# An image stage with a three-pass packed second query product and weight splits moved from VectorE to GpSimd

### Which function is being tuned?

```python
h = tokens(x, W, b, class_token, pos_embed)              # 16 x 197 x 192
h = concatenate([h, txt], axis=1)                        # 16 x 325 x 192
y = layernorm(h); q, k, v = split(y @ W_qkv + b_qkv)
h = h + einsum(einsum(q, k) / sqrt(192) * M, v)          # M: 0.99 ** (i - j), lower triangle
y = layernorm(h)
sig = sigmoid(y @ Wg.T); six highest of sig + e_bias; w = 2.5 * sig / sum of the six
routed = sum over chosen experts e, up to 192 rows each: w * (silu(y @ Wg_e) * (y @ Wu_e)) @ Wd_e
shared = silu(y @ Wsg) * (y @ Wsu) @ Wsd
out = h + routed + shared
```

### Which lines change?

Query part B: hi and lo columns of the combined matrix now lie side by side in one tile (qk), so that one matmul of 128 columns gives the hi product in rows 0 to 63 of the bank and the lo product in rows 64 to 127. Part B has three passes in place of five. The two halves are then added: ScalarE copies the lower half to a new tile (qB_sum), VectorE adds the upper half to it, and ScalarE and VectorE take qB_hi and qB_lo from that tile. The low parts of the shared expert's weights (s_lo, s_dn) are made on GpSimd instead of VectorE, at the end of its step; the 32 rows of s_dl stay on VectorE, after the loop. VectorE's order in a step changes: the experts' highest values, then query part A's low part and part B's sum, then the rest of the choice; the choice and the token rows change places, the reciprocals of the weights' sums come before the second norm's low parts, and the count of full slots is last. On TensorE the first third of the scores now comes before the running counts.

```diff
@@ -719,7 +724,24 @@
                     pool.tensor_tensor(p_lo[:, :, :], patches[:, :, 128:128 + REST], p_hi[:, :, :].bitcast(F32),
                                        ALU.subtract).then_inc(p_split, 1)
 
-                def step(n):
+                def shared_lo(half, i):
+                    pool.wait_ge(s_hi_set, i + 1 + half * PIECES)
+                    cols = bass.ds(i * PIECE, PIECE)
+                    pool.tensor_tensor(s_lo[:, half, cols], raw_s[:, cols], s_hi[:, half, cols].bitcast(F32),
+                                      ALU.subtract).then_inc(s_lo_set, 1)
+
+                def shared_down_lo(i):
+                    pool.wait_ge(sd_hi_set, i + 1)
+                    rows = bass.ds(i * 2, 2)
+                    pool.tensor_tensor(s_dn[:, rows, D:2 * D], raw_sd[:, rows, :], s_dn[:, rows, 0:D].bitcast(F32),
+                                       ALU.subtract).then_inc(sd_lo_set, 1)
+
+                def shared_end_lo():
+                    pool.wait_ge(sd_hi_set, FM // 2 + 1)
+                    pool.tensor_tensor(s_dn[:, FM - 1, D:2 * D], raw_sd[:, FM - 1, :], s_dn[:, FM - 1, 0:D].bitcast(F32),
+                                       ALU.subtract).then_inc(sd_lo_set, 1)
+
+                def step(n, shared=None):
                     begun = isinstance(n, int) and n == 0
                     if begun:
                         text_rows(n + 2)
@@ -730,13 +752,20 @@
                         if not begun:
                             text_rows(n + 2)
                         rstd_pool(pool, n1, n + 2)
+                    if shared is not None:
+                        shared()
 
                 for n in range(2):
                     rstd_pool(pool, n1, n)
                 step(0)
                 step(1)
-                with pool.Fori(2, B - 2) as i:
-                    step(i)
+                with pool.Fori(2, SPLIT_AT[0]) as i:
+                    step(i, lambda: shared_lo(0, i - 2))
+                with pool.Fori(SPLIT_AT[0], SPLIT_AT[1]) as i:
+                    step(i, lambda: shared_down_lo(i - SPLIT_AT[0]))
+                step(SPLIT_AT[1], shared_end_lo)
+                with pool.Fori(SPLIT_AT[1] + 1, B - 2) as i:
+                    step(i, lambda: shared_lo(1, i - (SPLIT_AT[1] + 1)))
                 step(B - 2)
                 step(B - 1)
 
...
@@ -841,8 +870,10 @@
                     act.wait_ge(qk_mm, 2 * n + 1)
                     act.activation(qA_hi[:, :], qA_ps, ACT.Copy).then_inc(q_hi_ready, 1)
                     act.wait_ge(qk_mm, 2 * n + 2)
-                    act.activation(qB_hi[0:DB, :], qB_ps, ACT.Copy)
-                    act.activation(qB_hi[DB:128, :], qB_ps, ACT.Copy).then_inc(q_hi_ready, 1)
+                    act.activation(qB_sum[DB:128, :], qB_ps[DB:128, :], ACT.Copy).then_inc(qB_half, 1)
+                    act.wait_ge(qB_ready, n + 1)
+                    act.activation(qB_hi[0:DB, :], qB_sum[DB:128, :], ACT.Copy)
+                    act.activation(qB_hi[DB:128, :], qB_sum[DB:128, :], ACT.Copy).then_inc(q_hi_ready, 1)
 
                 def values(n):
                     act.wait_ge(v_mm, n + 1)
...
@@ -1173,14 +1204,17 @@
                 def query(n):
                     pe.wait_ge(y1_A_split, n + 1)
                     wait(pe, sc_ready, 3 * n)
-                    for ps, cols in ((qA_ps, slice(0, 128)), (qB_ps, slice(128, MC))):
-                        passes = ((n1["hiA"], qv_hi[:, 0, cols]), (n1["hiA"], qv_lo[:, 0, cols]), (n1["loA"], qv_hi[:, 0, cols]),
-                                  (n1["st"], qv_hi[:, 1, cols]), (n1["st"], qv_lo[:, 1, cols]))
-                        for i, (x, w) in enumerate(passes):
-                            if i == 3 and ps is qA_ps:
-                                pe.wait_ge(n1["s_lo"], n + 1)
-                            mm = pe.matmul(ps, w, x[:, :], start=i == 0, stop=i == 4)
-                        mm.then_inc(qk_mm, 1)
+                    passes = ((n1["hiA"], qk[:, 0, 0:128]), (n1["hiA"], qk[:, 0, 256:2 * MC]), (n1["loA"], qk[:, 0, 0:128]),
+                              (n1["st"], qk[:, 1, 0:128]), (n1["st"], qk[:, 1, 256:2 * MC]))
+                    for i, (x, w) in enumerate(passes):
+                        if i == 3:
+                            pe.wait_ge(n1["s_lo"], n + 1)
+                        mm = pe.matmul(qA_ps, w, x[:, :], start=i == 0, stop=i == 4)
+                    mm.then_inc(qk_mm, 1)
+
+                    pe.matmul(qB_ps[:, :], qk[:, 0, 128:256], n1["hiA"][:, :], start=True, stop=False)
+                    pe.matmul(qB_ps[0:DB, :], qk[:, 0, 128:MC], n1["loA"][:, :], start=False, stop=False)
+                    pe.matmul(qB_ps[:, :], qk[:, 1, 128:256], n1["st"][:, :], start=False, stop=True).then_inc(qk_mm, 1)
 
                 def value(n):
                     wait(pe, h1_ready, n)
...
+                                           [v_lo[:, h, :] for h in range(2)])
                     mm.then_inc(v_mm, 1)
 
-                def score(n):
-                    pe.wait_ge(q_lo_ready, 2 * n + 2)
+                def score(n, parts=range(3)):
+                    if 0 in parts:
+                        pe.wait_ge(q_lo_ready, 2 * n + 2)
                     passes = ((n1["hiA"], qA_hi), (n1["hiA"], qA_lo), (n1["loA"], qA_hi), (n1["st"], qB_hi), (n1["st"], qB_lo))
-                    for t in range(3):
+                    for t in parts:
                         r, o = TL[t], t * 128
                         for i, (x, q) in enumerate(passes):
                             mm = pe.matmul(sc_ps[t][0:r, :], x[:, o:o + r], q[:, o:SP], start=i == 0, stop=i == 4)
...
@@ -1243,10 +1278,12 @@
                         tokens(n + 2, 1)
                     if more:
                         value(n + 1)
+                    if more:
+                        score(n + 1, [0])
                     if not isinstance(n, int) or n > 0:
                         running_counts(n - 1)
                     if more:
-                        score(n + 1)
+                        score(n + 1, [1, 2])
                     turn(n2, n)
                     if more:
                         attend(n + 1)
...
@@ -1603,16 +1641,24 @@
                     dve.wait_ge(q_hi_ready, 2 * n + 1)
                     dve.tensor_tensor(qA_lo[:, :], qA_ps, qA_hi[:, :].bitcast(F32), ALU.subtract).then_inc(q_lo_ready, 1)
 
+                def query_sum(n):
+                    dve.wait_ge(qB_half, n + 1)
+                    dve.tensor_tensor(qB_sum[DB:128, :], qB_ps[0:DB, :], qB_sum[DB:128, :], ALU.add).then_inc(qB_ready, 1)
+
                 def query_lo_B(n):
                     dve.wait_ge(q_hi_ready, 2 * n + 2)
-                    dve.tensor_tensor(qB_lo[0:DB, :], qB_ps, qB_hi[0:DB, :].bitcast(F32), ALU.subtract).then_inc(q_lo_ready, 1)
+                    dve.tensor_tensor(qB_lo[0:DB, :], qB_sum[DB:128, :], qB_hi[DB:128, :].bitcast(F32),
+                                      ALU.subtract).then_inc(q_lo_ready, 1)
+
...
@@ -1682,28 +1734,34 @@
                     aggr(n2, n)
                     if behind:
                         choices(n - 1)
-                        best_of(n - 1)
-                    else:
-                        token_rows(n + 2)
-                        token_stats(n + 2)
+                        highest_of(n - 1)
                     if more:
                         query_lo_A(n + 1)
+                        query_sum(n + 1)
+                    if not behind:
+                        token_rows(n + 2)
                     if behind:
-                        chosen_of(n - 1)
-                        if ahead:
-                            token_rows(n + 2)
+                        left_of(n - 1)
                     if more:
                         query_lo_B(n + 1)
                     if ahead and behind:
+                        token_rows(n + 2)
+                    if behind:
+                        chosen_of(n - 1)
+                    if ahead:
                         token_stats(n + 2)
+                    if more:
+                        decay_of(n + 1, 0)
                     if behind:
                         chosen_weights(n - 1)
                     if more:
-                        decay(n + 1)
+                        decay_of(n + 1, 1)
+                        decay_of(n + 1, 2)
+                    if behind:
+                        weight_sums(n - 1)
                     split_lo(n)
                     if behind:
                         count_full(n - 1)
-                        weight_sums(n - 1)
                     if shared is not None:
                         shared()
 
...
@@ -1713,16 +1771,18 @@
                 dve.wait_ge(wv_in, 16)
                 dve.tensor_tensor(raw_v, raw_v, last_v, ALU.subtract).then_inc(v_raw_set, 1)
                 dve.wait_ge(v_hi_set, 1)
-                dve.tensor_tensor(qv_lo[:, :, MC:MC + D], raw_v, qv_hi[:, :, MC:MC + D].bitcast(F32), ALU.subtract)
```

(55 more changed lines are left out.)

### What did one profiled run look like?

How to read it: one execution, slowest core, us unless ns; L and a number is a source line. 1 busy time by engine, 2 the same in 40 slices (tenths; PEclk the granted TensorE clock), 3 DMA queues, 4 the chain that set the end, 5 groups by cost and what they waited for, 6 DMA issues and landing times.

```text
span 652.4 us, 17464 instructions
## 1 busy us (share of the span) xinstructions
PE 639.1 (98%) x4877; PEld 618.1 (95%) x4878; DVE 505.6 (77%) x1553; ACT 377.5 (58%) x893; POOL 223.6 (34%) x326
## 2 busy tenths in 40 slices
PE   7999999999999999999999999999999999999997
PEld 7999999999999888889999999999999999999997
DVE  2568888888888888767878787878787878787863
ACT  1467676767766676535555555646464646464643
POOL 3233323333243210220343434343434343434340
PEclk9999999999999999999999999999999999999999
DMA  8356444555543333613454454545363635454452
GB/s 238 119 175 191 150 151 146 150 163 167 160 137 120 98 109 80 145 41 79 105 121 108 108 120 94 132 94 128 81 130 78 142 79 130 98 113 115 107 121 54
DMA packets 75044, 79.54 MB, mean 122 GB/s; under 512 B 6489, under 2 KB 66793, under 8 KB 75018
## 3 DMA queue, kind: packets, MB, share of 16 engines
q1 hardware_dynamic: 61498, 64.55, 33.4%
q0 software_dynamic: 11760, 12.31, 12.6%
q10 hardware_dynamic: 1760, 2.39, 1.2%
HBM read 51.91 MB, written 19.32 MB: 109 GB/s over the span
## 4 chain that ended last, share of the span: by engine, by line
PE 87%; DVE 5%; DMA 3%; issue 2%; ACT 1%; POOL 1%; ACTq 0%; DVEq 0%; POOLq 0%; SPq 0%
PE bank L1355 24%; PE bank L1320 12%; PE bank L1372 7%; PE bank L1131 6%; PE bank L1152 5%; PE bank L1212 4%; PE bank L1201 4%; PE bank L1373 3%; PE bank L1182 3%; PE bank L1334 2%; PE bank L1335 2%; PE bank L1336 2%; PE bank L1167 1%; PE bank L1170 1%; DMA base<-c_base 1%
## 5 line engine op out<-in xcount | busy, mean ns | idle before, releaser
L1859 DVE TENSOR_TENSOR s_inter<-s_gate,bank 128x384 f32<-128x384 f32 (+1 forms) x112 | 60.2, 539 | 43.4 <-PE bank L1355 35.0
L1372 PE MATMUL bank<-s_dn,s_in_hi 128*128 128x384 f32 (+1 forms) x287 | 87.6, 367 | 1.0 <-DVE s_in_lo L1867 1.0
L968 ACT ACTIVATE s_gate<-bank 128x384 f32<-128x384 f32 (+1 forms) x112 | 53.3, 477 | 58.1 <-PE bank L1355 58.1
L764 POOL DMA_INDIRECT result<-y_rows,put_idx x40 | 66.5, 1662 | 54.9 <-DVE y_rows L1846 39.3
L1355 PE MATMUL bank<-all_hiA,s_hi 128*128 (+4 forms) x210 | 73.8, 351 | 1.4 <-DVE s_inter L1859 1.3
L1373 PE MATMUL bank<-s_dn,s_in_lo 128*128 128x192 f32 (+1 forms) x287 | 72.1, 251 | 0.0
L1355 PE MATMUL bank<-all_B,s_hi 128*128 (+4 forms) x210 | 70.2, 334 | 0.0
L1355 PE MATMUL bank<-all_B,s_lo 128*128 (+4 forms) x210 | 70.2, 334 | 0.0
L1355 PE MATMUL bank<-all_loA,s_hi 128*128 (+4 forms) x210 | 70.0, 333 | 0.0
L1355 PE MATMUL bank<-all_hiA,s_lo 128*128 (+4 forms) x210 | 69.8, 332 | 0.0
L960 ACT ACTIVATE gate<-bank 116x192 f32<-116x192 f32 x80 | 26.5, 331 | 66.7 <-PE bank L1320 66.4
(11 more groups left out here) (242 smaller groups left out, 2116.7 us busy)
## 6 DMA issues: line engine op xcount, KB each, us to landing
raw_gu<-wgu SPq DMA_DIRECT2D x22, 464.0 KB, 3.7
raw_gu<-wgu SPq DMA_DIRECT2D x44, 232.0 KB, 4.9
patches<-xp SPq DMA_DIRECT2D x14, 588.0 KB, 4.4
down_w<-wdn SPq DMA_DIRECT2D x22, 348.0 KB
result<-s_rows POOLq DMA_DIRECT2D x12, 288.0 KB, 7.0
result<-h SPq DMA_DIRECT2D x16, 192.0 KB
yw_rows<-y SPq DMA_DIRECT2D x16, 192.0 KB
all_hiA<-y_hiA SPq DMA_DIRECT2D x16, 162.5 KB, 2.6
```

Source lines behind the costliest of these rows:

```text
L764: pool.indirect_dma_start(acc[:, :], bass.IndirectOffsetOnAxis(ap=put_idx[:, h:h + 1], axis=0), y_rows[:, h, :], None, compute_op=ALU.add) ...
L968: act.activation(s_gate[m % 2][0:r, 0:width], up_banks(m, alone)[0][0:r, 0:width], ACT.Silu).then_inc(s_gate_ready, 1)
L1372: pe.matmul(bank[0:r, 0:2 * D], s_in_hi[:, m, rows], s_dn[:, m, :], start=m == 0, stop=False)
L1859: dve.tensor_tensor(s_inter[m % 2][0:r, 0:width], s_gate[m % 2][0:r, 0:width], up, ALU.mult).then_inc(s_inter_ready, 1)
```

### What were the times without the change?

| | |
|---|---|
| median of 3 runs | 654.76 us (654.29 to 655.06) |
| profiled execution | 654.27 us, its span 652.4 us |
| granted TensorE clock over the span | 0.997 |
| busy, whole span | PE 639.1 us (98%), DVE 505.6 us (77%), ACT 377.5 us (58%), POOL 223.6 us (34%) |
| busy, 108 to 121 us (inside the images stage) | PE 13.00, DVE 11.46, ACT 8.82, POOL 4.56 of 13.00 us |

### What happened to the run time?

Change in run time: +2.0%.

The changed kernel takes 668.15 us (666.27 to 670.53), the kernel before 654.91 us beside it: a ratio of 1.0203 (1.0185 to 1.0221), slower by 13 us. The profiled execution took 666.78 us, its span is 665.0 us, 12.6 us over that of before.

A forecast was written before the change was run, and what follows sets the result against it. TensorE, busy throughout the images stage, was taken as the bound, with VectorE's chain to the logits limiting any saving. 2.8 us gained less 1.0 us at the ends gave 1.8 us: 653.0 us, from 650.6 to 655.0.

The forecast's parts named there:

- The passes: Query part B on TensorE: two matmul passes removed, starts 0.15 us apart, 0.30 us per step, 4.8 us over 16 images at most.
- The caution that a matmul taken out counts only as far as VectorE moves up: Images stage: TensorE's one regular wait is at the logits, 0.28 us each, so VectorE's chain there must move up too.
- The slack: VectorE's wait for ScalarE between the two norms' splits, 0.78 us per step, nearly used up by sum and reciprocals.
- The sum per step: Images stage: of 0.30 us saved, 0.2 us expected to survive in each of some 14 steps, 2.8 us.
- The ends: First and last image: the new round trip has little to hide behind; 1 us given back for both.
- The splits: Shared weights' low parts leave VectorE, giving 0.2 us per step at most; GpSimd has room for them.
- The strongest way to the other side: VectorE 0.3 us per step behind its slack, ScalarE held, logits and scores waiting longer: 656.2 us; chance of slower 0.14.

### Why was the prediction wrong?

The kernel took 668.15 us where 653.0 us were forecast and at most 655.0 us allowed. The main cause is the round trip that adds the two halves of part B (ScalarE copies, VectorE adds, ScalarE makes the high part, VectorE the low part). With the three passes, the order and GpSimd's splits kept and only this round trip taken out, the kernel took 653.62 us, 14.5 us less.

- **The passes: right in size, wrong in worth.** They were put at 0.30 us per step. With the sum out, three passes against five took 653.62 and 658.02 us, steps of 13.54 and 13.83 us. But put alone into the kernel before they left its step at 13.49 us: TensorE then waited for the low part of part B. The caution that a matmul taken out counts only as far as VectorE moves up was right; the place was not the logits but the scores.
- **The slack: the step that failed.** The prediction charged the sum (0.48 us) and the weights' reciprocals (0.35 us) against VectorE's wait for ScalarE before the second norm's low part, 0.78 us per step, and took that to be used up nearly whole; the two come to 0.83 us, already a little more. (The row that it cites has 176 ns and 0.04 us of idle time for the reciprocal; its 0.35 us also need the step before it, 0.16 us.) But that slack lies behind the point that matters. The sum stands ahead of two things that TensorE waits for earlier in the step, part B's low part for the scores and the choice of experts for the running counts. After the change 0.37 us of that slack were still idle in each step, while TensorE waited 0.28 us for the one and 0.37 us for the other. Slack at the end of an engine's list doesn't pay for work put in before an earlier release.
- **The order: not priced at all.** The scores' first third now runs ahead of the running counts. The transposes of the second norm wait until ScalarE has read out the counts, because of the bank they share; the counts now come late, so the transposes wait 0.26 us in each step. With five passes, no sum, the splits on GpSimd and the new order, that was the only new wait, and the step took 13.83 us against 13.49 us: 3.3 us over the whole kernel. The prediction never looked at what the counts release. The price holds only without the round trip: with the packing and its round trip put alone into the kernel before it took 678.30 us, 10 us more than with the new order and the splits.
- **The sum per step.** Forecast: 0.2 us gained. Measured: 0.63 us lost (13.49 to 14.12), which is 0.29 us gained by the passes, 0.34 us lost by the order and 0.58 us by the round trip, if they are put in one after another from the order on. The shares depend on that sequence: packing and round trip first lose 1.28 us (13.49 to 14.77), and the order and the splits then give back 0.65 us. With its work done but its result unused the round trip cost 0.34 us of the 0.58 us.
- **The ends: right kind, far too small.** One microsecond was set aside for both; they took 4.6 us (2.1 us up to the first image, less 0.4 us, and 2.9 us at the last). In the first two images the scores waited 1.19 and 1.11 us for part B, and 0.2 us at most without the round trip. At the last image TensorE waited 0.76 us for the choice and 2.02 us for part B, and the step took 15.82 us against 12.32 us without the round trip. The wait for part B was 1.6 us longer than without; 1.7 us more fit the clock, 5 us at a granted 0.66. With the work of the sum done but its result unused the waits there were 0.75 and 1.02 us; the clock fell as well (0.92 and then 0.74 over 5 us each, again 1.7 us), and the step took 14.93 us. So the fall needs no waiting of the engines for each other; without the round trip, with waits of 0.8 and 0.4 us, the clock stayed at 1.00. The Trainium skill, TensorE: Matmul & The Clock Gate (What's actually happening), says that activity releases a throttled clock and that an idle engine falls back to 1.2 GHz; the trace agrees, with a granted 0.50 for 2 us behind these waits.
- **The splits: right about GpSimd's room.** Moved alone they left the kernel at 654.68 us, a ratio of 0.9999. The 0.2 us per step that the prediction allowed for VectorE's relief was zero in the old order. Two VectorE operations with both inputs in SBUF did stretch in the changed kernel, the count of full slots from 418 to 670 ns (median) and the sum of gate and bias from 480 to 808 ns, while those that read a PSUM bank stayed at 0.49 us. The Trainium skill, SBUF — State Buffer (Who interferes with whom), has it that a VectorE instruction with two SBUF inputs contends with GpSimd's reads; the trace agrees with that. The count runs beside the moved splits. The sum of gate and bias runs beside GpSimd's low part of the patches, which both kernels make; it took 0.39 to 0.78 us before and 0.81 us in nearly every loop step of every kernel with the new order. It stands ahead of both releases that TensorE waits for, on the chain of waits of the changed kernel. Without the sum of part B this stretch went with a step of 13.54 us, and the packing alone in the old order lost more with less of it (429 ns), so it is not the main cause; how much of the loss in the changed kernel it makes, no run tests.
- **The strongest way to the other side** named the right engines (VectorE falls behind, ScalarE held by the sum, scores wait) and gave 656.2 us, 12 us too little: the waits for the choice and for the count were missing, the ends were too small, and the wait at the logits, which it had grow, stayed at 0.3 us.

What stays open: how the loop's 0.24 us of mutual waiting divides between ScalarE and VectorE, how the order's cost divides among its moves and whether the splits have a part in it, and what the stretched sum of gate and bias costs. In the changed kernel two loops close at almost the same time, TensorE's with the three waits and one that goes from VectorE over GpSimd's reciprocal root to ScalarE's norm; the chain of waits takes the second, with 17% VectorE over the whole span.

### What carries over to other kernels?

When a saving on the busiest engine is paid for with work on a helper, list every release that the helper gives behind the new work, with the time at which the busy engine picks each up, and charge the work against the earliest; a wait further on is not slack for it. An order is part of the price: look at what each moved step releases, also through a shared bank. A chain that hides in the loop stands open in the first and last iterations, and if it idles TensorE for microseconds there, the clock may be paid as well.

### What did the runs show of the hardware?

- TensorE busy for 2.22 of 5 us, with single waits of 0.76 and 2.02 us, was followed by 5 us at a granted clock of 0.66 and 2 us of it at 0.50; the same image without the round trip, with waits of 0.8 and 0.4 us, stayed at 1.00.
- A matmul with 128 columns of weights starts its successor after the same 0.15 us as one with 64, for 326 moving columns: the packed passes started at 102.84, 102.99 and 103.14 us.
- The same two passes were worth 4.4 us in one order of VectorE's work and about 1 us, inside the measurement's doubt, in the other.
